# Two query tiles split by keys, clears by DMA, and filler products in a four-layer transformer

### What does this kernel compute?

```python
h = modulate(norm(x), shift1, scale1)              # from silu(cond) @ W_ada
q, k, v = heads(h @ W_qkv + b_qkv)                 # layers 1 and 3 also norm q and k
attn = softmax(q @ k.T * 9 ** -0.5)
x = x + gate1 * ((attn @ v) @ W_proj + b_proj)
h = modulate(norm(x), shift2, scale2)
x = x + gate2 * (gelu(h @ W_fc1 + b_fc1) @ W_fc2 + b_fc2)
```

### Which lines change?

In layers 0 to 2, tiles 0 and 1 now attend in two parts, over key tiles 0 and 1 and then over 2 and 3; in layer 3 tile 0 keeps the split 3 and 1. Maxima in two parts put as many heads into a bank as fit, and products of the early part and of whole tiles use 128 rows of `q_rows` and `k_rows` (before, 96). Since rows 96 and 97 of `q_rows` are then read, they are zeroed by a transfer after each layer's queries from layer 1 on. The spare rows 81 to 127 are cleared by six transfers of 47 x 8 KB from a zeroed tile, instead of three ScalarE instructions; the weights of the later layers are issued after these have landed. Ahead of many waits TensorE runs up to 8 unread 128 x 128 x 512 bf16 products, as many as the plan's idle time there holds at 0.45 us each. ScalarE builds `spread`, and `mx_parts` has a buffer for each tile.

```diff
-EARLY = NT - 1
-LATE_HEADS = NT // (NT - EARLY)
-PARTED = (1, 1, 1, 1)
+EARLY = (2, 2, 2, 3)
+PARTED = (2, 2, 2, 1)
+TURN_US = 0.45
+MOST_TURNS = 8
...
+            if e == "PE":
+                idle[best[0]] = now - free_at[e]
...
+            def clear(rows):
+                for h in range(2):
+                    empty = W[MOE]["tail"][ONE + 1:ONE + 1 + P - PAIRS, 0:H * L // 4]
+                    part = rows[PAIRS:P, h * NT // 2:(h + 1) * NT // 2].rearrange("p t h q -> p (t h q)").bitcast(F32)
+                    sp.dma_start(part, empty).then_inc(rows_cleared, 16)
...
+            first_ada(slice(0, 2 * C), ada_first)
             sp.dma_start(X[:, 0], a["x"][:, 0]).then_inc(x_first, 16)
-            first_ada(slice(0, 2 * C), ada_first)
             sp.wait_ge(tails_cleared, 1)
             load_qkv(0)
             sp.dma_start(X[:, 1:NT], a["x"][:, 1:NT]).then_inc(x_in, 16)
+            sp.wait_ge(tails_cleared, LAYERS - 1)
+            clear(k_rows[0])
+            clear(q_rows)
             first_ada(slice(2 * C, 6 * C), ada_in[0])
             load_rest(0)
-            minus_rows(0)
+            clear(k_rows[1])
             sp.dma_start(small[:], a["small"]).then_inc(small_in, 16)
+            sp.wait_ge(rows_cleared, 16 * 6)
+            for n in range(2):
+                minus_rows(n)
             load_ada(1)
...
                     for j in range(SPLIT):
                         sp.dma_start(flat_rows(q_rows, t)[j::SPLIT],
                                      q_flat[:, no(*step) % 2]).then_inc(q_placed[t], 16)
+                    if l:
+                        sp.dma_start(q_rows[MROW:KROWS, t], k_rows[0][KROWS:2 * KROWS - MROW, 0]).then_inc(q_placed[t], 16)
...
+            def turn_on(step, bank):
+                for _ in range(min(MOST_TURNS, int(idle[step] / TURN_US))):
+                    pe.matmul(ps[:, bank], identb[:], identb[:].unsqueeze(1).broadcast_to([P, NT, P]), start=True, stop=True)
...
                 if kind == "max_rows":
                     t, part, hh = step[2:]
+                    take(ACT_BANK, act_read, *step)
+                    turn_on(step, ACTB)
                     pe.wait_ge(max_split, no("max_split", *step[1:]) + 1)
-                    take(ACT_BANK, act_read, *step)
-                    pe.transpose(ps16[:, ACTB, 0:P], mx_parts[:, part, hh], identb[:]).then_inc(max_rows, 1)
+                    pe.transpose(ps16[0:2 * HALF, ACTB, 0:P], mx_parts[:, t, part, hh], identb[:]).then_inc(max_rows, 1)
...
                 if kind == "xT":
+                    take(ACT_BANK, act_read, *step)
+                    turn_on(step, ACTB)
                     pe.wait_ge(x_normed, no("xn", *step[1:]) + 1)
...
-            act.wait_ge(zero_made, 1)
-            clear(k_rows[0])
-            clear(q_rows[:, 0:1])
...
-                    if (l, t) == (0, NT - 1):
-                        clear(k_rows[1])
-                        clear(q_rows[:, 1:NT])
...
                 if kind == "spread_a":
...
+                    if l == 0:
+                        act.wait_ge(rows_cleared, 16 * 6)
```

More of the change, by code:

```diff
@@ L83, in key_tiles, with scores_kind, heads_a_bank, scored_heads @@
         return range(NT)
-    return range(EARLY, NT) if part == LATE else range(EARLY)
+    return range(EARLY[l], NT) if part == LATE else range(EARLY[l])
 def turning(l, t, part):
     return ("turn_out" if t >= PARTED[l] else "turn_late" if part == LATE else "turn_early", l, t)
[L92 to L97, removed]
+def scores_kind(l, t, part):
+    return "max" if t >= PARTED[l] else "max_late" if part == LATE else "max_early"
+def heads_a_bank(l, t, part):
+    return NT // len(key_tiles(l, t, part))
+def scored_heads(step):
+    l, t, n = step[1:]
+    part = SOON if step[0] == "max_early" else LATE
+    count = heads_a_bank(l, t, part)
+    return part, n * count, count
+def half_scores(l, t, part, hh):
+    n = HALF // heads_a_bank(l, t, part)
+    return [(scores_kind(l, t, part), l, t, hh * n + i) for i in range(n)]
+def part_of(l, t, kt):
+    return SOON if t < PARTED[l] and kt < EARLY[l] else LATE
 def frees_wide(l, t):
@@ L188, in weighted, with early_exps @@
     return "pv" if t >= PARTED[l] else "pv_late" if part == LATE else "pv_early"
+def early_exps(l, t, hh):
+    return [("exp", l, t, g, kt) for g in range(hh * HALF // G, (hh + 1) * HALF // G) for kt in range(EARLY[l])]
 def dependencies():
@@ L297, in dependencies @@
                 split, rows = ("max_split", l, t, part, hh), ("max_rows", l, t, part, hh)
-                kind = last_scores(l, t, part, hh)[0]
-                n = HALF // LATE_HEADS if kind == "max_late" else HALF
-                scores = [(kind, l, t, hh * n + i) for i in range(n)]
+                scores = half_scores(l, t, part, hh)
                 for s in scores:
                     put(s, queries, *keys, following("scores", first(s)))
-                put(split, *[last(s) for s in scores], following(f"maxima{part}{hh}", (rows, "PE")))
+                put(split, *[last(s) for s in scores], following(f"maxima{t}{part}{hh}", (rows, "PE")))
                 put(rows, last(split), following(f"moved{part}{hh}", last(rows)))
                 if part == LATE and t < PARTED[l]:
-                    also(last(rows), (("exp", l, t, (hh + 1) * HALF // G - 1, EARLY - 1), "PE"))
+                    also(last(rows), *[(s, "PE") for s in early_exps(l, t, hh)])
             for g in range(NG):
@@ L369, in plan @@
     free_at = {e: 0.0 for e in ENGINES}
-    lines = {}
+    lines, idle = {}, {}
     ending, now = [], 0.0
@@ L420, in plan @@
     assert sum(map(len, order.values())) == len(after)
-    return order
+    return order, idle
 BANKS = {name: tuple(kinds) for name, (_, kinds) in HELD.items()}
@@ L451, in build @@
 def build(nc, a, out):
-    order = plan()
+    order, idle = plan()
     place_of = number(order)
@@ L481, in build @@
         mx = sb("mx", [P, NT, 2, H])
-        mx_parts = sb("mx_parts", [P, 2, NH2, P], BF16)
+        mx_parts = sb("mx_parts", [P, NT, 2, NH2, 2 * HALF], BF16)
         mx_moving = sb("mx_moving", [2 * HALF, 2, NH2, P], BF16)
@@ L501, in build @@
         pause = sb("pause", [P, 1])
-        zero = sb("zero", [P, 1])
         half = sb("half", [P, 1])
@@ L560, in build @@
         out_stored = sem("out_stored")
-        zero_made, rows_cleared, spread_made = sem("zero_made"), sem("rows_cleared"), sem("spread_made")
+        rows_cleared, spread_made = sem("rows_cleared"), sem("spread_made")
         ident_made, pool_presets, presets = sem("ident_made"), sem("pool_presets"), sem("presets")
@@ L617, in build, with split_before @@
         turns = {(part, hh): turns_of(part, hh) for part in range(2) for hh in range(NH2)}
+        def split_before(l, t, part, hh):
+            used = [s for s in turns[part, hh] if s[2] == t]
+            n = used.index(("max_rows", l, t, part, hh))
+            return no(*used[n - 1]) + 1 if n else 0
         def moved(l, t, part, hh):
@@ L646, in projection_bank, with queries_used @@
             return ps[:, OUTB if side(l, t) else WIDE]
+        def queries_used(l):
+            return 16 * (SPLIT * (l + 1) + l)
         def keys_used(l, t):
@@ L686, in first_ada @@
                 sp.dma_start(ada_tail[0][ONE:ONE + 1, columns], a["ada_tail"][0][ONE:ONE + 1, columns]).then_inc(signal, 16)
+            def clear(rows):
[3 more added lines that the diff above has]
+                    sp.dma_start(part, empty).then_inc(rows_cleared, 16)
             def minus_rows(n):
-                sp.wait_ge(rows_cleared, 1 + 2 * n)
                 sp.dma_start(k_rows[n][MROW:KROWS].rearrange("p t h l -> p (t h l)").bitcast(F32),
                              a["minus_ones"]).then_inc(minus_in, 16)
+            first_ada(slice(0, 2 * C), ada_first)
             sp.dma_start(X[:, 0], a["x"][:, 0]).then_inc(x_first, 16)
-            first_ada(slice(0, 2 * C), ada_first)
             sp.wait_ge(tails_cleared, 1)
@@ L697, in _ @@
             sp.dma_start(X[:, 1:NT], a["x"][:, 1:NT]).then_inc(x_in, 16)
+            sp.wait_ge(tails_cleared, LAYERS - 1)
+            clear(k_rows[0])
+            clear(q_rows)
             first_ada(slice(2 * C, 6 * C), ada_in[0])
             load_rest(0)
-            minus_rows(0)
+            clear(k_rows[1])
             sp.dma_start(small[:], a["small"]).then_inc(small_in, 16)
+            sp.wait_ge(rows_cleared, 16 * 6)
+            for n in range(2):
+                minus_rows(n)
             load_ada(1)
             load_ada(2)
-            sp.wait_ge(tails_cleared, LAYERS - 1)
             load_qkv(1)
@@ L713, in _ @@
                     t = step[2]
-                    if l == 0:
-                        sp.wait_ge(rows_cleared, 4 if t else 2)
                     sp.wait_ge(key_read, use(KEY_BANKS, *step) + 1)
@@ L719, in _ @@
                                      q_flat[:, no(*step) % 2]).then_inc(q_placed[t], 16)
-                    if (l, t) == (0, NT - 1):
-                        minus_rows(1)
```

(120 more changed lines are left out.)

### What does the profiler show before the change?

How to read it: one execution, slowest core, us unless ns; L and a number is a source line. 1 busy time by engine, 2 the same in 40 slices (tenths; PEclk the granted TensorE clock), 3 DMA queues, 4 the chain that set the end, 5 groups by cost and what they waited for, 6 DMA issues and landing times. The chain is left out here.

```text
span 511.5 us, 10932 instructions; the slowest of 8 cores (504.1 to 511.5 us)
## 1 busy us (share of the span) xinstructions
PE 418.0 (82%) x4145; PEld 303.0 (59%) x4145; DVE 308.6 (60%) x835; ACT 249.8 (49%) x563; POOL 82.7 (16%) x102
## 2 busy tenths in 40 slices
PE   6729999999965799789987688979999797777644
PEld 3316876777653357466774245668796785745324
DVE  6525457788453467878634658776779645582521
ACT  5462225766733145467672145555675652435211
POOL 5204000002555250000102010000004205002000
PEclk9955567999987568999998679979999995979556
DMA  7941000000010500000102101000000001000000
GB/s 173 303 155 57 1 2 2 3 3 2 28 53 27 172 2 4 27 3 2 29 1 79 52 2 29 3 1 2 3 1 3 28 1 53 26 2 2 1 0 7
DMA packets 11642, 17.18 MB, mean 34 GB/s; under 512 B 1934, under 2 KB 10427, under 8 KB 11442
## 3 DMA queue, kind: packets, MB, share of 16 engines
q1 hardware_dynamic: 11591, 16.48, 11.4%
HBM read 8.64 MB, written 0.07 MB: 17 GB/s over the span
## 5 line engine op out<-in xcount | busy, mean ns | idle before, releaser
L1153 DVE TENSOR_REDUCE mx<-ps 128x1 f32<-128x512 f32 (+1 forms) x208 | 126.3, 644 | 30.3 <-PE ps L828 28.8
L992 ACT ACTIVATE probs<-ps 128x512 f32<-128x512 f32 x208 | 115.2, 591 | 59.8 <-PE ps L846 58.4
L828 PE MATMUL ps<-k_rows,q_rows 96*128 96x512 bf16 (+1 forms) x208 | 80.1, 422 | 11.6 <-DVE mx L1153 9.4
L846 PE MATMUL ps<-q_rows,k_rows 128*128 128x128 bf16 x832 | 77.8, 233 | 7.7 <-ACT probs L992 6.2
L846 PEld LDWEIGHTS ps<-q_rows,k_rows 128*128 128x128 bf16 x832 | 60.3, 105 | 29.0 <-issue 10.7
L1270 DVE SCALAR_TENSOR_TENSOR hid<-hid,hid_x 128x640 f32<-128x640 f32 x50 | 40.8, 822 | 39.8 <-ACT hid L1034 35.1
L1388 POOL TENSOR_TENSOR rstd<-mv,half 128x1 f32<-128x1 f32 x29 | 16.3, 563 | 297.2 <-DVE mv L1219 253.7
L863 PE MATMUL ps<-probs,v_unit 128*32 128x128 f32 x1664 | 62.5, 289 | 1.5 <-ACT probs L992 1.3
L783 PE MATMUL ps<-hT,main 128*128 128x128 f32 x250 | 53.4, 298 | 5.6 <-ACT hT_tail L1014 4.5
L917 PE MATMUL ps<-main,hid 128*128 128x144 f32 x250 | 43.8, 329 | 12.9 <-DVE hid L1270 6.1
L863 PEld LDWEIGHTS ps<-probs,v_unit 128*32 128x32 f32 x1664 | 43.7, 114 | 14.2 <-issue 5.9
(11 more groups left out here) (172 smaller groups left out, 529.1 us busy)
## 6 DMA issues: line engine op xcount, KB each, us to landing
q_rows<-q_flat SPq DMA_DIRECT2D x39, 108.0 KB
k_rows<-k_flat SPq DMA_DIRECT2D x30, 108.0 KB
main<-in_main SPq DMA_DIRECT2D x1, 2666.0 KB, 18.2
main<-in_main SPq DMA_DIRECT2D x3, 720.0 KB, 8.0
ada<-in_ada SPq DMA_DIRECT2D x3, 432.0 KB
main<-in_main SPq DMA_DIRECT2D x4, 216.0 KB
q_rows<-mx_moving SPq DMA_DIRECT2D x34, 4.0 KB
ada<-in_ada SPq DMA_DIRECT2D x1, 288.0 KB
```

What stands on the lines that cost most here:

```text
L828: pe.matmul(bank[:, 0:tiles * P], q_rows[0:MROW, t, h], keys[0:MROW, 0:tiles, h], start=True, stop=True).then_inc(max_psum, 1)
L846: last = pe.matmul(bank[:, i * P:(i + 1) * P], k_rows[l % 2][:, kt, g * G + i], q_rows[:, t, g * G + i], start=True, stop=True)
L992: act.activation(flat(probs[:, n % RING]), ps[:, KEYB + bank % 2], ACT.Exp).then_inc(key_read, 1)
L1153: dve.tensor_reduce(mx[:, t, part, step[3]:step[3] + 1], scores[:, 0:width], AX.X, ALU.max).then_inc(max_read, 1)
```

### How long did it take before?

| | before |
|---|---|
| median of 3 runs | 513.47 us (513.34 to 514.89) |
| profiled execution, its own time | 513.23 us |
| its span on the slowest core (core 4) | 511.5 us |
| spans of the 8 cores | 504.1 to 511.5 us |
| mean granted TensorE clock of core 4 | 0.841 |
| TensorE products, weight loads | 418.0 us (82%), 303.0 us (59%) |
| VectorE, ScalarE, GpSimd | 308.6 us (60%), 249.8 us (49%), 82.7 us (16%) |
| score products for maxima (L828), for exponentials (L846), weighting (L863) | 80.1, 77.8, 62.5 us |

### What happened to the run time?

The edit cost 13.4% of the run time.

The changed kernel takes 583.47 us (median of 4 runs, 580.2 to 600.26) against 513.65 us for the kernel before (513.34 to 514.89): a ratio of 1.134, interval 1.1272 to 1.1409. The change costs 69 us (582.4 - 513.65); the prediction was 505 us, with a range of 489 to 519 us.

A forecast was written before the change was run, and what follows sets the result against it. The prediction took TensorE as the busiest engine (418.0 of 511.5 us), losing clock at a mean grant of 0.841. Its sum was 513.5 - 13 - 3 + 5 + 3, about 505 us, range 489 to 519 us.

The forecast's parts named there:

- The start: Before the first scores: new clears move 2.3 MB at about 300 GB/s, 8 us, less some 3 us; cost 5 us.
- Clock and fillers: TensorE in planned gaps: fillers remove half the low-clock time, 80 us; a third is TensorE-bound work, which halves: 13 us less.
- late fillers: TensorE: fillers that start late and hold up ready work cost another 3 us.
- The split: Three layer changes: early work begins after two key tiles, about 3 us each; VectorE adds about 2 per layer: 3 us net less.
- The maxima: Reduces of the maxima: they stay near 644 ns each.
- ScalarE's clears: Before the first keys' transfer lands at 34 us: these instructions, 3.61 us among them, end earlier, so removing them gains nothing.
- strongest way to slower: Whole kernel: clock does not rise, start loses its full 8 us, fillers overrun by 4 us in shorter gaps: 522 us.

### Why was the prediction wrong?

The main cause is the clearing transfers: each is 47 rows tall and ran at 28 GB/s with a DMA share of 0.07, so six of them (2.31 MB) held up the start until 100.4 us. Made 48 rows tall, and otherwise the same, they let the changed kernel take 512.4 us instead of 582.4. With ScalarE's clears put back the kernel took 503.6 us, and the transfers of 47 rows with the old split and without fillers took 601.8 us.

- **The start.** The prediction said that the clears are 2.3 MB at about 300 GB/s, 8 us, less 3 us for a key tile that the first scores no longer need. This is the step that failed. The place was right: the first keys' transfer stands behind everything that was issued earlier. The size was off by over ten times. The first scores moved from 37.4 to 127.9 us, 90.5 us; with the clears swapped for ScalarE's the kernel gains 78.8 us (582.4 - 503.6). The 300 GB/s came from weight loads of 128 rows and was applied to transfers of 47 without a row that showed one of that height. Of the 90.5 us, one row more took away 70.1.
- **What a row count does.** 0.07 is about one engine of 16, and 26 to 28 GB/s is about a twelfth of the 326 that 16 engines moved a moment later. The Trainium skill, "DMA: Bandwidth & Descriptors", section "Why a DMA increments its semaphore by 16 and not by 1", states that a transfer uses the largest number of engines up to 16 that divides the outermost dimension on both sides, and gives 127 partitions as a case of one engine. 47 is prime, so that rule gives one engine, and 48 gives 16; the shares of 0.07 and 1.01 agree with it. The clears of 48 rows also start at row 80 and not at 81, and no run changed the count alone.
- **A wait that was left out of the sum.** SyncE waits for the clears before it issues the later weights. So the clears and the weights follow one another instead of sharing the queue's time with the first projections. With 48 rows the clears land at 30.6 us, the first keys' copy is at 55.5 us, and the start is still 20 us later than before, where the prediction had 5. The clears of 48 rows also moved 161 GB/s and not 300. That the wait makes most of these 20 us is read from the trace; no run took it out alone.
- **Clock and fillers.** The prediction took 13 us for a higher clock and gave 3 back for late fillers. The fillers gained 4.5 us (508.1 to 503.6 us, with ScalarE's clears in both). By the mean grants of the slowest cores, 0.857 without and 0.909 with them, the time at 1.2 GHz fell from about 145 to 91 us, 54 us and not 80. The mechanism was right, and the useful products became 25.9 us shorter; but the fillers stood for some 20 us in the chain of work that ended last, where 3 us had been allowed for them.
- **The split.** Forecast 3 us less; split, 128 rows and the other small edits together measured about 4 us less (511.9 to 508.1). The split by itself was not run.
- **The maxima.** The prediction kept their reduces near 644 ns each. A bank of 512 columns took 685 ns before and 684 to 686 after, and all of them 136.8 and 136.6 us: right.
- **ScalarE's clears.** The prediction said that removing them gains nothing, since they end before the first keys land. That holds for the copy that waits for those keys: with the clears put back it comes at 33.5 us, released by a transfer and not by ScalarE. No run left the clears out without putting transfers in their place.

Without the start's term the forecast was 13 us less than before, and the kernel without the clearing transfers took 8 to 9 us less. So the terms of the layers were near together, in part by luck, since the fillers gave less than half of their net 10 us and the split and small edits a little more than their 3; one term of the start upset the sum. The prediction's strongest way to slower, 522 us, charged the clears with 8 us at the same wrong rate.

What stays open: from the first scores on, the kernel with 48-row clears is 15.1 us shorter than the one with ScalarE's clears. 9.1 us of that arise before the next layer's first projection, 5.8 of them at the first exponentials, which wait there for a transfer of minus ones. Most of the rest comes in the last layer, where the slowest core of the kernel with ScalarE's clears was granted 0.73 and 0.76 over 40 us and the other 1.00 and 0.91 in the same work; why its clock fell there no run shows.

### What carries over to other kernels?

Price a transfer by its own height, not by the rate of another: the DMA share of a window tells about how many engines carry it, and here one more row, 48 in place of 47, was worth 70 us, and the row more was one that is written later in any case. Before work is moved from an engine to the queue, look at what the queue already delays and at each wait that the move puts into the issuing engine. Fillers that keep the clock up are not free: here they shortened the useful products by 25.9 us and the kernel by 4.5. Setting their count by the gaps of a trace, rather than of a plan, is the next thing to try; no run did.

### What did the runs show of the hardware?

- One row more (48 for 47, rows 80 to 127 for 81 to 127) changed the clears from 28 GB/s at a DMA share of 0.07 to 161 GB/s at 1.01, and the kernel by 70 us.
- With clears of 47 rows queued, SyncE took 14.2 us for one issue, twice in a row, against 0.35 to 0.43 us for each of the weights' issues after the last clear.
- At the same full DMA share the clears of 48 rows moved 161 GB/s and the weights 302. The Trainium skill, "SBUF — State Buffer", section "Door 1: The DMA port swizzle", states that bandwidth depends on how many of 16 ports the partitions reach; by its formula rows 80 to 127 reach 8 of them. Half the rate, as an estimate from that, is in line with the two numbers, but no run here took other rows, and the weights come from elsewhere than the clears.
